# Convolving four kept pairs of a binary convolution block by rows instead of by image

## The diff under test

Only kept pairs 9 and 11 (whose x stays in the ring) are still swapped and convolved by image. Kept pairs 1, 3, 5 and 7 are convolved by rows. Their y_kept then has the upper quarter-rows of both images on partitions 0 to 63 and the lower ones on 64 to 127, so each half of their repeated load and of their store is made as two transfers of 64 partitions x 2 images x 784 values. Their stores, which were one transfer for each pair, are now made for each half as it is ready.

```diff
+    SWAPPED = RING - AGAIN
+    x_by_rows = x.rearrange("(p a) c h w -> p c a (h w)", a=2)
+    out_by_rows = out.rearrange("(p a) c h w -> p c a (h w)", a=2)
...
+        def swaps(k):
+            return keeps_conv(k) and k // 2 >= KEEPS - SWAPPED
...
+        def rows_of_kept(n, half, low):
+            here = kept_x(n)[0:C] if low else kept_x(n)[C:P]
+            first = half * HALF + (0 if low else HALF // 2)
+            return here[:, half * HALF:(half + 1) * HALF].rearrange("c (a f) -> c a f", a=2), \
+                slice(first, first + HALF // 2)
...
             def store_kept(u):
                 n, half = KEPT_AT.get(u, (KEEPS, 0))
-                if n >= KEEPS or n >= 2 and half == 0:
+                if n >= KEEPS:
                     return
...
-                store("kept", n, out_pairs[2 * kept_index(n) + 1], kept_x(n), half * HALF if n < 2 else 0,
-                      (half + 1) * HALF)
+                if n < 2:
+                    store("kept", n, out_pairs[2 * kept_index(n) + 1], kept_x(n), half * HALF, (half + 1) * HALF)
+                    return
+                for low in (True, False):
+                    here, some = rows_of_kept(n, half, low)
+                    sp.dma_start(out_by_rows[2 * kept_index(n) + 1][:, :, some], here).then_inc(kept_stored, 16)
...
             def load_again(n, half):
-                some = slice(half * HALF, (half + 1) * HALF)
                 pool.wait_ge(place_stored[n - 2][half], 16)
-                pool.dma_start(kept_x(n)[:, some], x_pairs[2 * kept_index(n) + 1][:, some]).then_inc(
-                    loaded_again[n - 2][half], 16)
+                for low in (True, False):
+                    here, some = rows_of_kept(n, half, low)
+                    pool.dma_start(here, x_by_rows[2 * kept_index(n) + 1][:, :, some]).then_inc(
+                        loaded_again[n - 2][half], 16)
...
-            act.wait_ge(neg_total_ready, 2)
-            sign_rows(1, x_of(1), neg_total[:, 1:2], 0, HALF_ROWS + 1).then_inc(second_signs, 1)
-            sign_rows(1, x_of(1), neg_total[:, 1:2], HALF_ROWS + 1, H).then_inc(signs_ready, 1)
+            new_signs(1)
...
-            dve.wait_ge(second_signs, 1)
-            swap_block(1, 0).then_inc(second_swapped, 1)
-            dve.wait_ge(signs_ready, 2)
-            swap_block(1, 1).then_inc(swapped_all, 1)
...
-            swap_both(3)
...
-                if i < KEEPS:
+                if swaps(k + 1):
                     swap_both(k + 1)
...
-                    elif k == 1:
-                        pe.wait_ge((second_swapped, swapped_all)[g], 1)
-                    elif g == 0 and keeps_conv(k):
-                        pe.wait_ge(swapped_all, k // 2 + 1)
+                    elif g == 0 and swaps(k):
+                        pe.wait_ge(swapped_all, k // 2 + 1 - (KEEPS - SWAPPED))
                     elif g == 0:
                         pe.wait_ge(signs_ready, k + 1)
-                    conv = by_image if k >= PAIRS or keeps_conv(k) else by_rows
+                    conv = by_image if k >= PAIRS or swaps(k) else by_rows
```

More of the change, by code:

```diff
@@ L162, in binary_conv_block @@
         first_signs = sem("first_signs")
-        second_signs = sem("second_signs")
-        second_swapped = sem("second_swapped")
         section_done = sem("section_done")
@@ L181, in binary_conv_block @@
         kept_scaled = sem("kept_scaled")
+        kept_stored = sem("kept_stored")
         added_kept = sem("added_kept")
@@ L302, in _ @@
                     sp.wait_ge(done, 16)
-            sp.wait_ge(others_stored, 16 * (STEPS - 2 + 1 + KEEPS - 2))
+            sp.wait_ge(others_stored, 16 * (STEPS - 2 + 1))
+            sp.wait_ge(kept_stored, 16 * 4 * (KEEPS - 2))
         @block.gpsimd
@@ L714, in half_of_kept @@
                 if n >= 2:
-                    dve.wait_ge(loaded_again[n - 2][half], 16)
+                    dve.wait_ge(loaded_again[n - 2][half], 32)
                 if n == 0:
@@ L824, in _ @@
                         if t == 0 and g == 0:
-                            pe.wait_ge(swapped_all, KEEPS + 1)
+                            pe.wait_ge(swapped_all, SWAPPED + 1)
                             pe.wait_ge(low_swapped, 1)
@@ L829, in _ @@
                         elif t:
-                            pe.wait_ge(swapped_all, KEEPS + t + 1)
-                    elif k == 1:
-                        pe.wait_ge((second_swapped, swapped_all)[g], 1)
-                    elif g == 0 and keeps_conv(k):
-                        pe.wait_ge(swapped_all, k // 2 + 1)
+                            pe.wait_ge(swapped_all, SWAPPED + t + 1)
+                    elif g == 0 and swaps(k):
+                        pe.wait_ge(swapped_all, k // 2 + 1 - (KEEPS - SWAPPED))
                     elif g == 0:
                         pe.wait_ge(signs_ready, k + 1)
-                    conv = by_image if k >= PAIRS or keeps_conv(k) else by_rows
+                    conv = by_image if k >= PAIRS or swaps(k) else by_rows
                     if 2 <= k <= PAIRS and not keeps_conv(k - 1):
```

## The program it belongs to

```python
xa = sign(group_norm(x, groups=32))
wc = clip(w - mean(w, axis=1), -1, 1)
wq = sign(wc) * mean(abs(wc), axis=(1, 2, 3))
y = conv3x3(xa, wq, padding=1) + b
y = (y - mean(y, (0, 2, 3))) * rsqrt(var(y, (0, 2, 3)) + EPS) * gamma + beta
out = x + relu(y)
```

## The kernel as it stood

| what | value |
|---|---|
| median of two runs | 210.62 us |
| profiled execution: its own time / span of its trace | 208.86 us / 207.0 us |
| PE busy | 168.8 us (82%) |
| DVE busy | 178.1 us (86%) |
| ACT busy | 161.9 us (78%) |
| POOL busy | 47.3 us (23%) |
| HBM read / written | 32.41 MB / 25.69 MB |
| last matmul of the first pass / scale and shift known | 115.8 us / 119.7 us |

### One profiled run, no edit

One profiled execution on the slowest core, in us unless ns is written; L12 is line 12 of the kernel. 1 busy time (PEld: TensorE's weight loads), 2 busy tenths in 40 slices (PEclk: granted clock), 3 DMA queues, 4 the chain that ended last, 5 costly groups with the idle time before them and its releaser, 6 DMA issues.

```text
span 207.0 us, 8217 instructions
## 1 busy us (share of the span) xinstructions
PE 168.8 (82%) x3770; PEld 123.1 (59%) x3770; DVE 178.1 (86%) x314; ACT 161.9 (78%) x118; POOL 47.3 (23%) x42
## 2 busy tenths in 40 slices
PE   0497897998999999999999987878298877699740
PEld 0354685678976677666666655566166665485620
DVE  2689779989999899998998999895898999999650
ACT  2588799996998999999557189989578889878440
POOL 1005567575542200000000001504306103400000
PEclk9999999999999999999999999999859999999996
DMA  5999999999999800000000019999999999997994
GB/s 194 430 359 401 393 356 360 334 379 367 403 352 396 332 3 5 3 3 3 3 3 3 3 59 364 288 402 424 424 419 431 414 426 429 410 415 299 417 410 206
DMA packets 7297, 58.61 MB, mean 283 GB/s; under 512 B 1248, under 2 KB 1248, under 8 KB 3936
## 3 DMA queue, kind: packets, MB, share of 16 engines
q1 hardware_dynamic: 6032, 51.53, 61.9%
q0 software_dynamic: 1152, 6.42, 8.2%
q10 hardware_dynamic: 80, 0.15, 0.3%
HBM read 32.41 MB, written 25.69 MB: 281 GB/s over the span
## 4 chain that ended last, share of the span: by engine, by line
PE 36%; DVE 32%; ACT 10%; DMA 9%; issue 8%; POOL 1%; SPq 1%; DVEq 0%
PE ps L774 36%; DVE x_all L732 8%; DMA x_all<-in_x_dram 5%; DMA out_dram<-x_all 5%; ACT signs L362 4%; ACT ps L488 4%; DVE swapped L531 3%; DVE swapped L532 3%; DVE stats_stage L615 2%; DVE stats_stage L614 2%; DVE x_all L707 2%; DVE x_all L711 2%; DVE sums L514 2%; DVE swapped L546 2%; DVE swapped L539 2%
## 5 line engine op out<-in xcount | busy, mean ns | idle before, releaser
L774 PE MATMUL ps<-signs,w_taps 64*64 64x392 bf16 x2592 | 164.2, 330 | 22.0 <-DVE x_all L732 16.7
L774 PEld LDWEIGHTS ps<-signs,w_taps 64*64 64x64 bf16 x2592 | 118.4, 107 | 64.2 <-issue 25.0
L774 PE MATMUL ps<-swapped,w_taps 64*64 64x392 bf16 x1152 | 103.5, 334 | 0.0
L362 ACT ACTIVATE signs<-x_all,neg_total 128x3136 bf16<-128x3136 f32 (+4 forms) x36 | 75.5, 2106 | 12.2 <-PE ps L774 8.7
L774 PEld LDWEIGHTS ps<-swapped,w_taps 64*64 64x64 bf16 x1152 | 64.3, 108 | 1.5
L488 ACT ACTIVATE ps<-ps,shift,scale 128x1568 f32<-128x1568 f32 (+1 forms) x21 | 32.7, 1562 | 12.9 <-PE ps L774 11.6
L732 DVE TENSOR_TENSOR x_all<-x_all,ps 128x1568 f32<-128x1568 f32 (+1 forms) x21 | 35.8, 1711 | 5.5 <-ACT ps L488 5.0
L614 DVE BATCH_NORM_STATS2 stats_stage<-ps 128x6 f32<-128x392 f32 x40 | 22.6, 566 | 3.3 <-PE ps L774 2.8
L608 DVE BATCH_NORM_STATS2 stats_stage<-y_kept 128x6 f32<-128x448 f16 x42 | 23.4, 614 | 0.8 <-ACT y_kept L394 0.6
L329 POOL DMA_DIRECT2D x_all<-in_x_dram x8 | 4.7, 591 | 80.1 <-DMA out_dram<-x_all 79.9
L615 DVE BATCH_NORM_STATS2 stats_stage<-ps 128x6 f32<-128x392 f32 x40 | 22.3, 557 | 0.0
(11 more groups left out here) (64 smaller groups left out, 72.7 us busy)
## 6 DMA issues: line engine op xcount, KB each, us to landing
x_all<-in_x_dram SPq DMA_DIRECT2D x15, 1568.0 KB, 8.9
out_dram<-x_all SPq DMA_DIRECT2D x11, 1568.0 KB, 9.2
out_dram<-x_all SPq DMA_DIRECT2D x10, 784.0 KB, 6.4
x_all<-in_x_dram POOLq DMA_DIRECT2D x8, 784.0 KB, 12.0
x_all<-in_x_dram SPq DMA_DIRECT2D x2, 784.0 KB, 5.7
y_kept<-in_L_conv_w_dram ACTq DMA_DIRECT2D x1, 144.0 KB, 2.5
y_kept<-in_L_conv_w_dram SPq DMA_DIRECT2D x1, 144.0 KB, 3.6
params<-in_L_conv_b_dram SPq DMA_DIRECT2D x2, 0.2 KB, 6.2
```

The lines of the kernel that those rows point to most:

```text
L362: return nc.scalar.activation(signs[:, j, first + 1:end + 1, 1:W + 1], x_pair[:, first * W:end * W].rearrange("p (h w) -> p h w", w=W), AC ...
L774: return nc.tensor.matmul(ps[col:col + C, bank, 0:CHUNK], w_taps[row:row + C, tap, :], rows, start=(tap == 0), stop=(tap == TAPS * TAPS - 1))
```

## On the chip

New time over old: 1.044, so slower.

The changed kernel takes 220.59 us in the median of 11 runs, the kernel before 210.30 us in ten runs. The ratio is 1.044, with a 95% interval of 1.031 to 1.058; it leaves the slow, disturbed executions out on both sides, which is why it lies a little under the ratio of the medians, 1.049, and the profiled execution, 221.57 us, is one of those left out (those kept took 216.41 to 218.96 us). Its trace spans 219.8 us.

The account below looks back on a forecast made before the run. Matmuls were taken to bound the kernel until about 116 us, transfers with VectorE from about 132 us. The sum was 208.9 - 3 + 18, about 224 us, range 203 to 236 us, slower at 0.67.

Parts of the forecast that it names:

- the transfers set the pace of the second pass: From about 132 us the transfers, together with VectorE, set the pace, with DMA engines always busy at 425 to 430 GB/s.
- transfers over half the partitions go slower: Second pass: if 64-partition transfers get half the rate, the 12.85 MB of repeated loads and stores take 60 us, not 30.
- the loss would be 18 us, out of 30 us for half the rate: Second pass: of the 30 us lost if half-partition transfers run at half rate, 18 us were counted as an estimate.
- the halves overlap little: Low and high transfers, one behind the other in one queue, overlap little; stores of another queue may fill in beside loads.
- the first pass wins 3 us: Until about 116 us: TensorE can win back at most its 4.9 us of waits, of which 3 us were counted.
- late loads would hold VectorE up: Second pass: GpSimd issues 16 loads instead of 8, and a late load holds up VectorE's additions; no separate size given.

## Review

### Why the prediction was right

The main cause: in the second pass, where the DMA engines are saturated (busy share 1.00 and more in the stretches read), the repeated loads and the stores of four pairs, 12.85 MB, were put into transfers that each take one half of the partitions, 0 to 63 or 64 to 127, in runs of 3136 bytes. They occupy the 16 DMA engines 10.7 us longer (the time of all packets, divided by 16, is 145.1 us before and 155.8 after, for the same bytes; in the second pass alone 78.6 and 88.3), and the kernel takes 1.044 times as long; the medians are 220.59 and 210.30 us. With these transfers made over all 128 partitions at once (whole-width) in runs of 6272 bytes, and nothing else put back, it took 0.984 times the time before, with 79.8 us of packets in the second pass.

- That the transfers set the pace of the second pass and would carry the loss: right. In seven traces of this kernel and its variants the packet time goes with the time: 145 to 148 us at ratios of 0.98 to 1.005, 153 us at 1.03, 156 us at 1.044. (The eighth, with fewer matmuls in the second pass, has 156 us at 1.063.) The stores left over at the end show it too: the trace ends 9.5 us behind VectorE's last addition (4.7 before), 7.4 us with half-width transfers in long runs, 9.2 us with half-width stores and whole-width loads, and 5.8 us with all transfers whole-width.
- That transfers over half the partitions go slower: right, and shown by itself. Two transfers of 64 partitions with long runs, split into lower and upper half, took 1.029 times the time before; split into even and odd partitions, with the same count, bytes and runs, 1.005. In the second pass the packets took 84.6 and 78.9 us. The Trainium skill, "SBUF — State Buffer", section "Door 1: The DMA port swizzle", says that the rate depends on how many of the 16 DMA ports the partitions of a transfer reach, and that 0 to 63 reach eight of them. The direction agrees with 84.6 against 78.9 us.
- That the loss would be 18 us, out of 30 us for half the rate: too much, and the largest miss. Against whole-width transfers the change lost 12.0 us in the medians (220.59 against 208.57 us) and 8.5 us of packets in the second pass. The half of the partitions alone makes 4.8 us of these, the runs of 3136 bytes alone next to nothing (79.9 against 79.8 us), and the rest comes only where both meet. At half the rate the packets of 12.85 MB would have taken 30 us more, so "the halves overlap little", by which most of the 30 us was counted, did not hold in its effect. Whether the low and the high transfers overlapped one another or other transfers filled in beside them, no run separates. The Trainium skill, "SBUF — State Buffer", section "Can I just issue two DMAs to hit both halves?", has two such transfers gain only 6% over one. By it, as an estimate, nearly the full 30 us would be lost, and here the measurement decides, 4.8 us for a mixture of loads and stores.
- That the first pass wins 3 us: not borne out. Its last matmul ended at 115.7 us against 115.8, and scale and shift were known between 119.1 and 120.6 us in all eight traces. The 2.9 us of waits for swapping copies went, but 1.9 us of waits without a named releaser came (1.2 us before, 3.1 after), and VectorE's 9.6 us less work brought the end of the pass no nearer. Taking part of the sum of TensorE's waits as a gain was the error: a wait that is taken away can be followed by another. What ended the new ones stays open.
- That late loads would hold VectorE up: not seen. In the second pass no trace puts a wait of VectorE down to a load. With whole-width loads and the stores of the change the ratio was 1.027, with both as in the change 1.044, and the intervals overlap, so how much time the loads cost is not fixed.

That 224 us came close to 220.59 us is in part luck. The sum started 1.4 us too low (208.9 us, one profiled execution, where the median is 210.30), took off 3 us that did not come, and added a loss 6 to 8 us too large; these partly cancel.

TensorE stands on 54% of the chain after, at a granted clock of 0.83 from 150 to 200 us, and yet a slow TensorE is not needed for the loss. With five of nine taps in the second pass the kernel took 222.04 us, and TensorE waited 37.9 us for VectorE's additions; with half-width transfers in long runs 4.5 points over whole-width were lost at a granted clock of 1.00 from 170 to 200 us. What the clock adds to the 220.59 us is not isolated: in the profiled execution 8.1 of the 12.8 us more lie between scale and shift and VectorE's last addition (90.7 us against 82.6), where 85.3 us were measured with half-width transfers in long runs and 82.8 us whole-width.

### What to carry to other kernels

Before moving a layout change into the transfers of a stage whose DMA engines are saturated, compute what those transfers become: which partitions, what run length. A copy on an engine that is hardly waited for may be cheaper than a transfer over one half of the partitions: here the copies that went had cost TensorE 2.9 us of waits, and taking them away won nothing. If 64 partitions at a time must be moved, every second one went at the full rate here where one half did not (78.9 against 84.6 us of packets). Sum the packet time of the DMA queues, share times span, on both sides: it shows a slower transfer even where the busy share stays at 100%. Sum it for the stage in question alone: of 1.5 us between two variants here, 1.3 lay in a first pass whose transfers were the same.

### What the runs showed of the hardware

- Pairs of transfers over partitions 0 to 63 and 64 to 127 occupied the engines for 5.7 us more over 12.85 MB than pairs over even and odd partitions (84.6 against 78.9 us in the second pass); halving the rate would have been 30 us.
- Runs of 3136 in place of 6272 bytes cost nothing in transfers over 128 partitions (79.9 against 79.8 us of packets in the second pass), but 3.7 us in transfers over one half (88.3 against 84.6).
- Issuing a store from SyncE took 332 ns in the median before. For the half-width stores it took 1076 ns in long runs and 1807 ns in the change, up to 3.3 us, but 567 ns for even and odd partitions. It is no measure of the loss: with five of nine taps the same stores as in the change took 751 ns, at the same packet time (87.8 against 88.3 us) and no faster kernel. What holds the issue up was not tested.
- Less work for TensorE went with a lower clock: with 80 instead of 144 matmuls for a pair, and longer waits between them, the granted clock from 150 to 170 us was 0.58, between the levels of 1.2 and 2.4 GHz, against 0.83 in the change; the kernel got no faster by it.
